# A fused attention and MLP network on one core: another order of the MLP steps on three engines, and more constant products in the waits

## The diff under test

In the MLP steps, TensorE does the centring before the q product instead of after it, and the variance between the k and the v product instead of after both. ScalarE does the deviation before the second half of the softmax (heads 4 to 7) instead of after it. VectorE does the cosine product first, then the first row maximum, the residual and the second row maximum; the sum of squares comes before the MLP's norm, the reciprocal after it, and the eviction of q's lower half after the normalising of q and k. Outside the MLP steps, constant products are added in five places: 8 before the first q product of all, 14 before the first of the second block (its wait for the attention's exponentials is moved ahead of them), 8 in the second step of that block, 4 more in the handover (14 in place of 10), and 18 in three rounds of the attention, each pair behind a wait for an exponential. `keep_busy` now reads 256 words of the constants as 512 bfloat16 columns, and takes a bank.

```diff
--- before.py
+++ after.py
@@ -579,14 +579,23 @@
         def _(pe):
             mm, tr = nc.tensor.matmul, nc.tensor.transpose
+            def keep_busy(count, bank=0):
+
+                bits = C[:, 0:256].bitcast(BF)
+                for _ in range(count):
+                    mm(PS[:, bank, :], bits[:, 0:128], bits, start=True, stop=True)
+
             def q_product(t):
                 (L, b, j), n = t, num(t)
+                if isinstance(b, int) and n == 0:
+                    keep_busy(8)
+                if isinstance(b, int) and n == 32:
+
+                    pe.wait_ge(m_exp, 3 * PAIRS)
+                    keep_busy(14)
                 pe.wait_ge(h_ready, n + 1)
                 if isinstance(b, int) and n in (0, 16):
                     pe.wait_ge(w_split, n // 16 + 1)
-                if isinstance(b, int) and n == 32:
-
-                    pe.wait_ge(m_exp, 3 * PAIRS)
                 if isinstance(b, int) and n == 0:
                     pe.wait_ge(vecs_done, 1)
                 if not (isinstance(b, int) and n == 0):
@@ -603,9 +612,11 @@
                 mm(out, hi, w_lo, start=False, stop=False)
                 return mm(out, lo, w_hi, start=False, stop=True)
-            def kv_products(t):
+            def kv_products(t, between=None):
                 L, b, j = t
                 split_product(qk_ps[:, 512:1024], L, j, 1).then_inc(qk_done, 1)
+                if between is not None:
+                    between()
                 split_product(v_ps, L, j, 2).then_inc(qkv_done, 1)
             def qk_transposes(t):
@@ -760,18 +771,18 @@
                     project(t4)
                 if t3 is not None:
                     p_transposes(t3, t2, tile(L, b, j, 5) if j == 0 else None)
+                if mlp_due:
+                    mlp_centre(t4)
                 if t0 is not None:
                     q_product(t0)
                 if t4 is not None and not mlp_due:
                     project(t4)
-                if mlp_due:
-                    mlp_centre(t4)
                 if t0 is not None:
-                    kv_products(t0)
+                    kv_products(t0, (lambda: mlp_variance(t4)) if mlp_due else None)
                 if opens(L, b):
                     last_heads(j)
-                if mlp_due:
-                    mlp_variance(t4)
+                if opens(L, b) and j == 1:
+                    keep_busy(8, 3)
                 if t1 is not None:
                     qk_transposes(t1)
                 if opens(L, b):
@@ -975,10 +986,6 @@
                 for u in units:
                     s_unit(u // 5, u % 5)
-            def keep_busy(count):
-
-                for _ in range(count):
-                    mm(PS[:, 0, :], identb, cb[:, 1:5, :].rearrange("p i n -> p (i n)"), start=True, stop=True)
             def handover():
@@ -1001,7 +1008,7 @@
                 project(t4)
                 p_transposes(t3, t2, None)
                 pe.wait_ge(m_f, 1)
-                keep_busy(10)
+                keep_busy(14)
                 pv(t3)
                 _, t1, t2, t3, t4 = stages(1, BATCH, 2, False)
@@ -1129,6 +1136,11 @@
                     if kind == "scores" and r < PAIRS and 5 * r + i >= AHEAD:
                         if r < LAG:
                             keep_busy(2)
+                        if LAG <= r < LAG + 3 and i in (1, 2, 3):
+                            unit = 2 if i == 3 else 1
+                            if r > LAG:
+                                pe.wait_ge(m_exp, 3 * (r - LAG - 1) + unit + 1)
+                            keep_busy(2, 2 * unit)
                         s_unit(r, i)
                     if kind == "scores" and i == 0 and PAIRS <= r < PAIRS + 3:
                         early_centre(r - PAIRS)
@@ -1271,7 +1283,7 @@
                     softmax(t2, range(0, 4))
                 if t3 is not None:
                     pt_evict(t3)
-                if t2 is not None:
+                if t2 is not None and not mlp_due:
                     softmax(t2, range(4, 8))
                 if mlp_due:
                     mlp_squares(t4)
@@ -1283,6 +1295,7 @@
                     q = norm_index(t4[0], t4[1])
                     log_deviation(q, o_ps, 0)
                     inverse_deviation(q, 0)
+                    softmax(t2, range(4, 8))
                 if t1 is not None:
                     k_evict(t1)
                 if t0 is not None and not mlp_due:
@@ -1520,6 +1533,9 @@
                 n = num(t)
                 dve.wait_ge(sq_done, n + 1)
                 V.reduce_sum(sums[:, :, 0:1], sq.rearrange("p (g d) -> p g d", d=DH), AX).then_inc(ss_done, 1)
+
+            def guard(t):
+                n = num(t)
                 dve.wait_ge(ss_done, n + 1)
                 if not isinstance(t[1], int) or n:
                     dve.wait_ge(lnq_done, n)
@@ -1690,19 +1706,19 @@
                     block_norm(1, 1)
                     masks()
                     tables(0)
-                if t2 is not None:
+                if mlp_due:
+                    rotate(t1)
+                    row_max(t2, 0)
+                    residual(t4)
+                    row_max(t2, 1)
+                    mlp_copy(t4)
+                    rotated_rest(t1)
+                if t2 is not None and not mlp_due:
                     row_max(t2, 0)
                 if t1 is not None and not mlp_due:
                     rotate(t1)
-                if t2 is not None:
+                if t2 is not None and not mlp_due:
                     row_max(t2, 1)
-                if mlp_due:
-                    residual(t4)
-                    if t1 is not None:
-                        rotate(t1)
-                    mlp_copy(t4)
-                    if t1 is not None:
-                        rotated_rest(t1)
                 if t3 is not None:
                     pt_evict(t3)
                 if t1 is not None and not mlp_due:
@@ -1711,18 +1727,21 @@
                     residual(t4)
                 if t0 is not None and j < 3:
                     low_part((L, b, j + 1))
+                if mlp_due:
+                    sum_squares(t0)
+                    mlp_norm(t4)
                 if t2 is not None:
                     reciprocal(t2)
                 if t0 is not None and not mlp_due:
                     sum_squares(t0)
-                if t1 is not None:
+                if t0 is not None:
+                    guard(t0)
+                if t1 is not None and not mlp_due:
                     q_lower(t1)
-                if mlp_due:
-                    mlp_norm(t4)
-                    if t0 is not None:
-                        sum_squares(t0)
                 if t0 is not None:
                     normalise(t0)
+                if mlp_due:
+                    q_lower(t1)
                 if first_step:
                     block_norm(2, 2)
                     block_norm(3, 3)
```

## What the kernel has to compute

```python
def _layer(x, wqkv, qs, ksc, wo, lg, lb, w1, b1, w2, b2):
    h = shift_token(x)
    qkv = h @ wqkv                       # q, k, v of 8 heads
    q = l2norm(q) * qs; k = l2norm(k) * ksc
    q, k = rotary_xpos(q, k)             # cosine product + sine product
    o = local_attention(q, k, v)         # scores, mask, softmax, values
    x = x + o @ wo
    h = shift_token(x)
    mu = h.mean(-1, keepdims=True); var = h.var(-1, keepdims=True)
    h = (h - mu) / jnp.sqrt(var + 1e-05) * lg + lb
    a, g = jnp.split(h @ w1 + b1, 2, axis=-1)
    return x + (a * jax.nn.gelu(g, approximate=False)) @ w2 + b2

x = x + 0.5 * ffn(layernorm(x))          # two layers
x = x + attention(layernorm(x))          # 16 heads, causal
x = x + 0.5 * ffn(layernorm(x))          # two layers again
```

## Where the time went without the edit

| | |
|---|---|
| time, median of 3 runs | 1039.09 us (1038.07 to 1043.6) |
| profiled execution, its own time | 1043.39 us |
| profiled execution, span | 1041.6 us |
| busy PE / PEld | 940.4 us (90%) / 639.9 us (61%) |
| busy DVE / ACT / POOL | 788.2 us (76%) / 689.1 us (66%) / 501.7 us (48%) |
| mean granted TensorE clock | 0.973 of full speed |

### One profiled run, no edit

The page is one execution under the profiler, slowest core; times in us unless marked ns, Lnnn a source line. Parts: engine busy times, 40 slices in busy tenths (PEclk is TensorE's granted clock), DMA queues, the critical chain, the costliest instruction groups (busy, mean ns, idle before and its releaser), DMA issues. The chain is left out here.

```text
span 1041.6 us, 23565 instructions
## 1 busy us (share of the span) xinstructions
PE 940.4 (90%) x8231; PEld 639.9 (61%) x8231; DVE 788.2 (76%) x1364; ACT 689.1 (66%) x1848; POOL 501.7 (48%) x503
## 2 busy tenths in 40 slices
PE   6699999999999999898998986799999999999986
PEld 3576767676776756444444533576767667676754
DVE  4787878787787975676786855797878879787864
ACT  3478677777767774345654564687777777777864
POOL 5585547475655633133332234564646556373610
PEclk8799999999999999989998998899999999999999
DMA  7101001010100003030303000010101000010011
GB/s 223 33 22 32 20 20 30 15 28 22 32 20 20 20 21 100 3 90 5 93 3 93 3 2 11 21 26 16 30 20 28 23 23 22 21 30 20 20 31 32
DMA packets 30204, 34.47 MB, mean 33 GB/s; under 512 B 5511, under 2 KB 21175, under 8 KB 30135
## 3 DMA queue, kind: packets, MB, share of 16 engines
q1 hardware_dynamic: 28663, 33.04, 12.2%
q10 hardware_dynamic: 1152, 0.52, 0.2%
q0 software_dynamic: 320, 0.01, 0.0%
HBM read 6.10 MB, written 1.05 MB: 7 GB/s over the span
## 5 line engine op out<-in xcount | busy, mean ns | idle before, releaser
L1212 ACT ACTIVATE arena<-PS,arena 128x128 f32<-128x128 f32 x512 | 182.0, 375 | 111.7 <-DVE arena L1579 111.6
L2009 POOL TENSOR_TENSOR arena<-arena,sinT 128x512 f32<-128x512 f32 x128 | 191.3, 1516 | 112.2 <-DVE arena L1534 112.0
L2028 POOL TENSOR_TENSOR arena<-arena 128x1024 f32<-128x1024 f32 x64 | 121.9, 1905 | 87.7 <-DVE arena L1587 87.7
L646 PE MATMUL PS<-arena 128*64 128x128 f32 x1024 | 126.8, 277 | 22.2 <-ACT arena L1193 20.9
L646 PEld LDWEIGHTS PS<-arena 128*64 128x64 f32 x1024 | 111.3, 138 | 53.3 <-ACT arena L1193 44.9
L2022 POOL TENSOR_TENSOR arena<-arena 128x256 f32<-128x256 f32 x64 | 71.8, 1122 | 129.8 <-DVE arena L1548 125.7
L648 PE MATMUL PS<-arena 128*64 128x128 f32 x1024 | 126.8, 277 | 0.0
L1579 DVE TENSOR_REDUCE arena<-PS 128x4 f32<-128x512 f32 x128 | 87.9, 687 | 32.1 <-PE PS L648 31.3
L648 PEld LDWEIGHTS PS<-arena 128*64 128x64 f32 x1024 | 111.3, 138 | 0.0
L1212 ACT ACTIVATION_READ_ACCUMULATOR arena<-PS,arena 128x1 f32 x512 | 109.1, 213 | 0.0
L602 PE MATMUL PS<-wqkv_s,h_in 128*128 128x512 f32 x192 | 92.1, 480 | 8.9 <-DVE h_in L1516 7.9
(11 more groups left out here) (207 smaller groups left out, 2142.9 us busy)
## 6 DMA issues: line engine op xcount, KB each, us to landing
arena<-arena SPq DMA_DIRECT2D x128, 128.0 KB, 2.3
arena<-nsq SPq DMA_DIRECT2D x72, 128.0 KB
arena<-in_L_ffn_wqkv_dram SPq DMA_DIRECT2D x2, 768.0 KB, 7.2
arena<-constants_dram SPq DMA_DIRECT2D x1, 768.0 KB, 7.3
arena<-arena SPq DMA_DIRECT2D x48, 4.0 KB, 1.8
out_dram<-arena SPq DMA_DIRECT2D x3, 256.0 KB, 2.3
w_s<-in_L_ffn_w_dram SPq DMA_DIRECT2D x1, 682.0 KB, 7.8
arena<-in_L_attn_x_dram ACTq DMA_DIRECT2D x8, 64.0 KB, 3.6
```

The source lines that it names most:

```text
L646: mm(o[0:64].rearrange("p (a c) -> p a c", a=2), qz[:, h, 0:64], split, start=False, stop=h % 4 == 3)
L1212: last = A(p_s[:, k, h, :], sc_ps[:, h * 128:(h + 1) * 128], ACT.Exp, bias=nmax[:, k, h:h + 1], accum_out=den[:, k, h:h + 1])
L2009: last = P.tensor_tensor(rs[:, 512 * c:512 * c + 512].rearrange("p (h a d) -> p h a d", h=HEADS, a=2), swapped, sinT[:, L % 2, j, c, :].re ...
L2028: P.tensor_tensor(p_s[:, k, :, :], p_s[:, k, :, :], rden[:, k, :].rearrange("p (h o) -> p h o", o=1).broadcast_to((128, HEADS, 128)), ALU. ...
```

## Forecast, written ahead of the run

TensorE, closely followed by ScalarE, was taken to bound the MLP steps, VectorE the start. The sum was 1039.1 + 3 (MLP steps) - 6.4 (constant products) = 1035.7 us; predicted 1035.5 us, range 1026 to 1043 us.

## Measured

The edit cost 0.58% of the run time.

The changed kernel is slower: 1049.37 us (median of 6 runs, 1039.14 to 1051.32) against 1042.27 us (median of 6 runs of the kernel before in the same sessions, 1038.07 to 1044.2). The ratio is 1.0058, 95% interval 1.0032 to 1.0084, so the loss is 6 us, between 3 and 9 (the two medians are 7.1 us apart).

A forecast was written before the change was run, and what follows sets the result against it.

The forecast's parts named there:

- TensorE could save about 1 us per MLP step, which was not counted on: MLP steps: TensorE idle time and gaps could yield about 1 us per step, 14 us over 14 steps; not expected.
- ScalarE is late behind the moved softmax half, and the table load and the down product with it: MLP steps: GELU's table load at 146.65 instead of 146.42, down product behind it; 0.2 us per step, 3 us over 14.
- The gate product starts at 143.9 us of the trace before instead of 144.08: MLP step: centring to deviation about 0.7 us earlier, then 1.5 us of softmax, putting the gate at 143.9.
- The softmax starts 0.8 us later because the cosine product comes first: MLP step: cosine product first delays the first row maximum and the softmax start some 0.8 us past 135.59.
- The constant products gain 6.4 us: Outside the MLP steps: added products act through TensorE's clock, taking 6.4 us off the time.
- 3 us in the early attention: Early attention: half clock from about 453.3 to 463.9 us costs 5 us; eighteen products, 1.7 us in waits, gain 3 us.
- 1.2 us before the second block's first product: Second block's opening: a 4.13 us wait holds 14 products (3 us); products behind run at full clock, gain 1.2 us.
- 1.7 us at the transposes after a wait of 2.71 us: Transposes after that wait took 1.89 us against 1.06 elsewhere; with the output product behind them, gain 1.7 us.
- 0.5 us at the start: Start of the kernel, where VectorE bounds: the constant products gain 0.5 us.
- The way to slower: MLP steps and attention: ScalarE delay 0.7 us per step, eighteen products outside waits without holding clock; 1046 us; slower by over 0.5%: 0.15.

## Afterwards

### Why the prediction was wrong

The prediction was 1035.5 us, some 3.6 us below its base, with 3 us lost in the MLP steps and 6.4 us gained by the constant products. Measured was a loss of 6 us (3 to 9), and the time of 1049.37 us lies above the range. Of the 13.9 us between the two, 3.2 us are the base: the median of three runs, 1039.09 us, was low against the 1042.27 us of six.

**The main cause of the measured outcome** is ScalarE's exchange in the MLP steps: the softmax's second half, 1.5 us of work that had filled the wait for the centred rows, was put behind the deviation. With the new order alone, without the added constant products, the kernel took 1049.3 us, its ratio to the kernel before 1.0065 (1.0044 to 1.0086). With ScalarE's exchange undone in that order, it took 1042.7 us, the ratio 1.0008 (0.9992 to 1.0024), and an MLP step, from its score products to those of the next step, 19.16 us instead of 19.67; with that exchange alone made in the old kernel, the step took 21.23 us instead of 19.26 and the kernel 1076.1 us. The rest of the new order only repays part: VectorE's new order 1.15 us per step (21.23 to 20.08 us), TensorE's 0.41 us (20.08 to 19.67 us). The net is 0.41 us in each of fourteen steps. And what the new order gives on TensorE and VectorE where ScalarE keeps its old one is only 0.10 us per step (19.26 to 19.16 us), 1.4 us in all, which the times do not resolve.

Point by point:

- *TensorE could save about 1 us per MLP step, which was not counted on.* The 0.24 us at the gate product were read as weight load; they are idle time before it, a wait for the norm. With ScalarE's exchange undone the new order saved 0.10 us per step.
- *ScalarE is late behind the moved softmax half, and the table load and the down product with it.* The mechanism was right. The size was off: 0.2 us per step was forecast and 0.43 measured (table load at 14.12 us of the step instead of 13.69). 3 us over 14 steps became 5.6 us in the traces.
- *The gate product starts at 143.9 us of the trace before instead of 144.08.* This step failed. It started 11.64 us into its step instead of 11.35, so 0.29 us later. I had the centring, the copy, the squares and the deviation 0.7 us earlier; TensorE's centring came 0.50 us and the copy 0.40 us earlier, and the variance then waited 0.49 us for the squares as before. So the deviation was 0.3 us later than in the forecast, and with it the moved softmax half and all that follows it on ScalarE. Another 0.1 us was missing in the forecast's own terms: the deviation of the trace before ended at 143.23, and 0.7 us less and 1.5 us of softmax more are 144.03, not 143.9.
- *The softmax starts 0.8 us later because the cosine product comes first.* Right as a fact (0.70 us) but without a price: with the first row maximum put back in front, the softmax started at 2.85 us and the MLP step still took 19.68 us.
- *The constant products gain 6.4 us.* This step failed by the larger amount. Alone in the old order they gave a ratio of 0.999 (0.9973 to 1.0008), so -1 us, between -2.8 and +0.8. The traces of before and after show where the three parts of the sum went:
  - *3 us in the early attention.* The stretch of half clock at 453.5 to 463.7 us was gone, but one at 474.5 to 481.3 us stood behind the next waits, 6.8 us long instead of 10.2. Half of the difference, an estimate, leaves 1.7 us gained, against 3.9 us for the products themselves, partly in waits (six of the eighteen, those of the first of the three rounds, have no wait added in front of them). From the last score products of the first block to the end of the attention's last transposed scores it was 236.2 us before and 236.1 after.
  - *1.2 us before the second block's first product.* A wait of 4.13 us was taken to be free for the 14 products. Its first 2.7 us are a wait for the attention's last exponentials, behind which the products have to stand; the q product came 5.5 us after the attention's last products instead of 4.1. The q, k and v products then ran at full clock, which about repaid it.
  - *1.7 us at the transposes after a wait of 2.71 us.* Right: they took 1.09 us instead of 1.89, and the next step's scores came 1.6 us earlier by that trace.
- *0.5 us at the start.* No gain: the first products ran at full clock, and the wait for VectorE behind them grew from 3.6 to 5.8 us.
- *The way to slower* (ScalarE 0.7 us late per step, and the eighteen products in the attention without effect, 1046 us) pointed the right way in both halves and was given too little weight. Its sizes were not the measured ones: the delay was 0.43 us per step, and not only the eighteen but all the constant products together gained no more than 3 us.

Stretches of TensorE, from windows of the kernel after (length, busy time of PE, PEld, DVE, ACT and POOL with counts, granted clock, DMA share, GB/s); first the early attention, free of the low clock there, then where it fell instead:

```profile
452.00:456.00 4.00, 3.19 (x23) 1.59 (x21) 3.90 (x11) 2.79 (x4) 2.90 (x5) 1.00 0.03 6
456.00:460.00 4.00, 3.70 (x27) 2.07 (x26) 2.98 (x7) 2.61 (x3) 2.50 (x3) 1.00 0.36 108
...
474.00:478.00 4.00, 3.47 (x13) 1.60 (x14) 2.48 (x6) 1.77 (x3) 0.21 (x1) 0.56 0.02 6
478.00:482.00 4.00, 4.00 (x29) 1.41 (x31) 1.79 (x6) 1.02 (x1) 0.00 (x0) 0.58 0.02 3
```

And TensorE's timeline of the kernel after, where the clock fell, and at the second block's opening; the L586 rows are the constant products:

```profile
472.30 1.10 PE L914 MATMUL PS<-nsq,C 128*128 128x512 f32 x2 [0.89 <-ACT nsq L1324]
...
474.53 0.61 PE L962 MATMUL PS<-arena 72*128 72x512 bf16 x1 [1.14 <-DMA arena<-nsq]
...
636.69 3.18 PE L586 MATMUL PS<-C 128*128 128x512 bf16 x14 [2.71 <-ACT arena L1383]
639.52 0.58 PE L611 MATMUL PS<-wqkv_s,h_in 128*128 128x512 f32 x1
...
652.06 1.09 PE L634 MATMUL PS<-C,arena 128*128 128x128 f32 x8 [0.99 <-POOL arena L2041]
```

Two waits of 0.89 and 1.14 us stand close before the new stretch of half clock (0.50 of full speed, the 1.2 GHz level, from 474.5 to 481.3 us; the rows of 474 to 482 us hold some full clock too). All eight kernels have such a stretch, 3 to 14 us long. Counted from the last score products of the first block, the first one begins 77 and 80 us later in the two kernels with the added constant products, and 56 to 60 us later in the six without them. The Trainium skill, in "TensorE: Matmul & The Clock Gate", section What's actually happening, states that the clock is gated by how busy the engine has been recently; by that, holding the clock in one place says nothing of the next wait. The trace agrees: the granted clock stood at 1.00 from 452 us on and fell behind the waits at 472 and 474 us.

That the moved stretch cancels the gain in the attention is read from one trace of each kernel. That the constant products as a whole are worth less than 3 us is measured.

### What to carry to other kernels

An engine with a fixed order that has to wait for a value from elsewhere should do in that wait the work that is ready: bringing a short chain forward on ScalarE while its input still needs 1.3 us here only turned filled time into idle time, and what was pushed back turned up at a later wait (here the gate product and the table load). Before such an exchange, list for every engine what stands behind the piece that moves back, the small ones too: with the exchange on ScalarE alone, one reciprocal of 0.2 us that stood in front of the norm held the norm for the softmax, and the step took 21.2 us; with VectorE's new order, which has it behind the norm, 20.1 us. And products that are to fill a wait need both its ends: a wait of 4.13 us whose first 2.7 us belong to a semaphore that they themselves need has room for 1.4 us only.

### What the runs showed of the hardware

In the MLP steps GpSimd's pair of sine products (L2009, after L2028) ran for 3.54 us instead of 2.50, since VectorE's cosine product, 1.23 us with two SBUF operands, now starts at the same time. Before, it started 3 us later. The pair before and after:

```profile
134.47 2.50 POOL L2009 TENSOR_TENSOR arena<-arena,sinT 128x512 f32<-128x512 f32 x2 [1.58 <-DVE arena L1534]
```

```profile
136.39 3.54 POOL L2028 TENSOR_TENSOR arena<-arena,sinT 128x512 f32<-128x512 f32 x2 [1.59 <-DVE arena L1550]
```

The first product of the pair took 2.31 us, the second 1.27 us. With the first row maximum put back in front, the cosine product began 1 us later, and it was the second that took 2.25 us. The added time did not set the length of the step: the pair was as slow in the new order with the softmax's second half in its old place, and those MLP steps were the shortest of all, 19.16 us. The Trainium skill, "GPSIMD Engine Reference", section 8. Key points, says that the two engines share SBUF interfaces and that VectorE instructions with two SBUF inputs contend with GpSimd; the trace agrees, with 1.04 us added beside an instruction of 1.23 us.

The table load took 1.28 us in every kernel, and the first GELU began 1.29 us after its start. The Trainium skill, "ScalarE: Activation LUTs", section What ACT_TABLE_LOAD costs, states about 1283 ns for the load, which agrees, and about 1380 ns of drain besides, which does not show in this step: the rows leave no gap for it, and the measurement decides.
